# Four elementwise operations of a fused attention and FFN layer, moved from VectorE to GpSimd

**Profile.** One profiled execution on the slowest core, in us unless ns is written; L12 is line 12 of the kernel. 1 busy time (PEld: TensorE's weight loads), 2 busy tenths in 40 slices (PEclk: granted clock), 3 DMA queues, 4 the chain that ended last, 5 costly groups with the idle time before them and its releaser, 6 DMA issues.

```text
span 4397.0 us, 59625 instructions; the slowest of 8 cores (4380.8 to 4397.0 us)
## 1 busy us (share of the span) xinstructions
PE 3457.5 (79%) x19811; PEld 1670.7 (38%) x20160; DVE 1223.0 (28%) x2246; ACT 1981.5 (45%) x2896; POOL 131.2 (3%) x292
## 2 busy tenths in 40 slices
PE   1422388888889888888888898888888898889897
PEld 1221243443434343443434343434434343434342
DVE  0100132323333232324233332323242332323231
ACT  4322263545545353635445363636354463536251
POOL 1111000000000000000000000000000000000000
PEclk9655699999999999999999999999999999999997
DMA  6587544434343534434343435344343435344332
GB/s 153 115 136 121 156 131 141 147 120 161 111 156 115 171 116 153 139 121 158 118 152 126 146 118 180 118 142 149 118 162 115 155 110 171 115 134 142 125 127 79
DMA packets 276420, 596.39 MB, mean 136 GB/s; under 512 B 71072, under 2 KB 71072, under 8 KB 258720
## 3 DMA queue, kind: packets, MB, share of 16 engines
q1 hardware_dynamic: 236192, 464.63, 32.8%
q0 software_dynamic: 39936, 127.94, 10.8%
HBM read 558.92 MB, written 60.82 MB: 141 GB/s over the span
## 4 chain that ended last, share of the span: by engine, by line
PE 55%; DMA 13%; ACT 12%; issue 10%; DVE 9%; POOL 0%; DVEq 0%; ACTq 0%; SPq 0%; POOLq 0%
PE psB L510 11%; PE psB L527 11%; PE psA L487 8%; PE psA L553 7%; PE psB L553 6%; PE psA L679 5%; DMA WD<-wdT_s 4%; PE psA L599 3%; DVE STAT L445 3%; DMA wgT_s<-WGU 2%; DMA wuT_s<-WGU 2%; DVE GBUF L572 2%; ACT GBUF L374 2%; ACT GBUF L370 2%; ACT GBUF L568 2%
## 5 line engine op out<-in xcount | busy, mean ns | idle before, releaser
L487 PE MATMUL psA<-WA,XN 128*128 128x512 bf16 x3027 | 739.4, 403 | 221.4 <-DVE TM L455 158.8
L527 PE MATMUL psB<-XN,WGU 128*128 128x512 bf16 x3025 | 736.3, 385 | 34.1 <-ACT GBUF L568 29.7
L510 PE MATMUL psB<-XN,WGU 128*128 128x512 bf16 x2883 | 703.6, 382 | 20.9 <-PE psA L599 7.1
L487 PEld LDWEIGHTS psA<-WA,XN 128*128 128x128 bf16 x3072 | 310.7, 103 | 645.5 <-issue 338.3
L553 PE MATMUL psA<-WD,HID 128*128 128x512 bf16 x1504 | 401.3, 387 | 101.1 <-ACT XN L430 41.4
L535 DVE TENSOR_TENSOR HID<-psB,TSC 128x512 bf16<-128x512 f32 x384 | 262.6, 691 | 774.2 <-PE psB L527 388.5
L527 PEld LDWEIGHTS psB<-XN,WGU 128*128 128x128 bf16 x3072 | 302.3, 99 | 407.0 <-issue 62.5
L510 PEld LDWEIGHTS psB<-XN,WGU 128*128 128x128 bf16 x3072 | 284.9, 98 | 335.0 <-issue 23.0
L568 ACT ACTIVATE GBUF<-psA,CST 128x1024 f32<-128x1024 f32 x32 | 35.6, 1113 | 828.0 <-PE psB L553 782.8
L553 PE MATMUL psB<-WD,HID 128*128 128x512 bf16 x1504 | 401.5, 388 | 2.0 <-issue 0.4
L617 DVE TENSOR_TENSOR PT<-PT,EB 128x512 bf16<-128x512 bf16 x496 | 210.7, 426 | 485.7 <-ACT PT L612 462.9
(11 more groups left out here) (69 smaller groups left out, 2569.8 us busy)
## 6 DMA issues: line engine op xcount, KB each, us to landing
WGU<-wgT_s SPq DMA_DIRECT2D x384, 256.0 KB, 2.7
WGU<-wuT_s SPq DMA_DIRECT2D x384, 256.0 KB, 2.8
WD<-wdT_s SPq DMA_DIRECT2D x192, 512.0 KB, 3.7
XL<-x POOLq DMA_DIRECT2D x16, 2048.0 KB, 10.3
WA<-wkT_s SPq DMA_DIRECT2D x32, 1024.0 KB, 8.5
WA<-wvT_s SPq DMA_DIRECT2D x32, 1024.0 KB, 8.3
XE<-x POOLq DMA_DIRECT2D x16, 2048.0 KB, 10.2
WA<-wqT_s SPq DMA_DIRECT2D x32, 1024.0 KB, 6.1
```

What stands on the lines that cost most here:

```text
L487: last = e.matmul(psA[:, 512 * tc:512 * tc + 512], XN[p1][:, 512 * dc + 128 * tc:512 * dc + 128 * tc + 128], wap[:, 512 * dc:512 * dc + 51 ...
L510: last = e.matmul(psB[:, go:go + 512], gap[:, goff + 128 * dc:goff + 128 * dc + 128], XN[p][:, 512 * dc:512 * dc + 512], start=(dc == 0), ...
L527: last = e.matmul(psB[:, uo:uo + 512], uap[:, uoff + 128 * dc:uoff + 128 * dc + 128], XN[p][:, 512 * dc:512 * dc + 512], start=(dc == 0), ...
```

**Starting point.**

| what | before |
|---|---|
| measured times | 4406.64 and 4689.45 us (median 4548.04) |
| the profiled execution | 4398.51 us |
| its span on the slowest core | 4397.0 us (the eight cores: 4380.8 to 4397.0) |
| TensorE matmuls busy | 3457.5 us, 79% |
| ScalarE busy | 1981.5 us, 45% |
| VectorE busy | 1223.0 us, 28% |
| GpSimd busy | 131.2 us, 3% |
| mask multiplies on VectorE (L617) | 496 of 426 ns, 210.7 us |
| epilogue multiplies and adds (L572, L576) | 64 each of 1226 ns, 78.4 us each |
| LayerNorm adds (L409) | 64 of 1221 ns, 74.1 us |

**Task.**

```python
xn = layernorm(x)
q, k, v = l2norm(xn @ Wq.T), l2norm(xn @ Wk.T), xn @ Wv.T      # per head
a = softmax(q @ k.T + alibi, masked to rel = kpos - qpos < 0 or rel >= 128)
s = (a @ v) @ Wo.T
h = silu(xn @ (wg / 127).T) * (xn @ (wu / 127).T)
g = silu(h @ (wd / 127).T)
out = x + s * g
```

**Change tried.** Four operations are put on GpSimd's list instead of VectorE's: the addition of the mean term in `ln_apply`, the multiplication and the addition in `epilogue_tc`, and the multiplication of the exponentials by the mask table EB in `attn_qb`. Operands, shapes, types, buffers and the order of the program stay as they are. `ndma=0` tells the planner that the operation is not a transfer, so that GpSimd's own semaphore `gpc` counts it. GpSimd's list also holds the loads of `x` and the stores of the output.

```diff
@@ ln_apply
-                P.op("dve", (lambda e, tc=tc: e.tensor_tensor(
+                P.op("gp", (lambda e, tc=tc: e.tensor_tensor(
                     TM[:, 1024 * tc:1024 * (tc + 1)],
                     TM[:, 1024 * tc:1024 * (tc + 1)],
                     st(LNMR4 + tc).broadcast_to([128, 1024]), ALU.add)),
                     reads=[bLN1, bTM4[tc]], writes=[bTM4[tc]],
-                    tag=f"lnad{gt}_{tc}")
+                    tag=f"lnad{gt}_{tc}", ndma=0)
@@ epilogue_tc
-            P.op("dve", (lambda e, tc=tc: e.tensor_tensor(
+            P.op("gp", (lambda e, tc=tc: e.tensor_tensor(
                 GBUF[:, :], GBUF[:, :],
                 SBUF_S[:, 1024 * tc:1024 * tc + 1024], ALU.mult)),
-                reads=[bG, bSB4[tc]], writes=[bG], tag=f"sg{g}_{tc}")
-            P.op("dve", (lambda e, tc=tc: e.tensor_tensor(
+                reads=[bG, bSB4[tc]], writes=[bG], tag=f"sg{g}_{tc}", ndma=0)
+            P.op("gp", (lambda e, tc=tc: e.tensor_tensor(
                 XE[:, 1024 * tc:1024 * tc + 1024],
                 GBUF[:, :],
                 XE[:, 1024 * tc:1024 * tc + 1024], ALU.add)),
-                reads=[bG, bXE4[tc]], writes=[bXE4[tc]], tag=f"addx{g}_{tc}")
+                reads=[bG, bXE4[tc]], writes=[bXE4[tc]], tag=f"addx{g}_{tc}",
+                ndma=0)
@@ attn_qb
-                    P.op("dve", (lambda e, b=b, ci=ci: e.tensor_tensor(
+                    P.op("gp", (lambda e, b=b, ci=ci: e.tensor_tensor(
                         PT[:, 2048 * ci + 512 * b:2048 * ci + 512 * b + 512],
                         PT[:, 2048 * ci + 512 * b:2048 * ci + 512 * b + 512],
                         EB[:, 2048 * ci + 512 * b:2048 * ci + 512 * b + 512],
                         ALU.mult)),
                         reads=[bEB, bPT[ci][b]], writes=[bPT[ci][b]],
-                        tag=f"emul{g}_{qb}_{ci}_{b}")
+                        tag=f"emul{g}_{qb}_{ci}_{b}", ndma=0)
```

**Effect.** Slower: a run takes 6.7% more time than it did.

| | before | after |
|---|---|---|
| median of the timed executions | 4399.06 us (10) | 4755.83 us (13) |
| ratio of undisturbed executions | | 1.0671, 95% interval 1.0641 to 1.0701 |
| that ratio on 4399.06 us | | 4694 us, 295 us more |

The kernel became 6.7% slower. Its span went from 4390.7 to 4658.6 us, 268 us more.

A forecast was written before the change was run, and what follows sets the result against it. TensorE, working in order, was taken to set the pace; epilogue 86, attention 60 and LayerNorm 32 us sum to 178 us, so 4,398 becomes about 4,580. It predicted 4,585 us, 8 times in 10 between 4,490 and 4,740.

The forecast's parts named there:

- attention term: Products with V: at twice VectorE's time the fourth mask multiply comes about 1 us late, 60 times, 60 us.
- The path argument: TensorE sets the pace in order; buffers freed or filled late stop it at epilogue, attention and LayerNorm; 178 us in all.
- way to no slowdown: GpSimd works wide tiles as fast as VectorE, only the freed VectorE queue shows: about 4,370 us; within 2%: 0.10.
- GpSimd at 2.5 times VectorE's time: Upper bound of the ratio for the moved operations: the three places together add some 340 us.
- One ratio for all four operations: Every moved operation summed at twice VectorE's time, bounded between equal and 2.5 times; at 1.96 about 170 us.
- The epilogue term: Silus wait through one GBUF: 7.4 us more, VectorE gets back about 2 us; net 5.4 us in 16 tiles, 86 us.
- The LayerNorm term: Four adds take 4.63 us; twice that adds 4.6, half taken as hidden: 14 times, 32 us.

**Why the prediction was right, and its attention term too small.**

**The cause.** The kernel got slower mainly because TensorE, in attention, waits for the mask multiplies right before its products of the masked exponentials with V, and these multiplies take longer on GpSimd. With the mask multiplies alone on GpSimd the kernel was 3.83% slower (168 us of the 295); with only those of the first of two key blocks there, which have a whole FFN unit before anything waits for them, it was 0.06% slower, interval -0.22 to 0.34. The epilogue alone cost 2.15% (95 us), the LayerNorm add alone 0.29% (13 us, interval from below zero). The three parts make 276 us; each has an interval of 11 us or more to either side, so nothing shows that they worsen each other.

**The path argument held.** The prediction said that TensorE, in program order, is stopped at three places, by buffers that are freed or filled late, and that the price there is GpSimd's longer time. It named all three places and forecast 4,585 us in a range of 4,490 to 4,740; the ratio gives 4694. Its way to no slowdown, that GpSimd works wide tiles as fast as VectorE, is out: the moved operations take 1.55 to 2.70 times as long. But the sum was 178 us where 295 were measured, and the order of the terms was not right: it had the epilogue first (86 us) and attention second (60 us). The measured time is inside the range because its upper end allowed for GpSimd at 2.5 times VectorE's time; the 340 us given for that case are too many by the prediction's own steps, which make some 310 to 330.

**The term that was too small is attention: 60 us forecast, 168 measured.** The prediction put twice VectorE's time on every operation, so that the fourth mask would come about 1 us late in each of 60 blocks. The mask multiply takes 1152 ns against 426, 2.70 times, and four in a row take 4.48 us in place of 1.89, 2.37 times; by the prediction's own reckoning that is 1.6 us late, or 97 us. The products in fact are done 2.1 us later in each block (3.23 us from the first's start to the last's end, 2199.60 to 2202.83, with the masks alone moved, against 1.14), because the last quarter of them starts 0.25 us behind its mask and takes another 0.40: 60 times, 125 us. The rest of the loss stands behind these waits, and the prediction had no term for it: with the masks alone moved the gate matmuls of the FFN were busy for 759.6 us, 733.2 before, since behind 22 of 64 blocks eight of them took 3.04 to 3.58 us in place of 1.89. In one such stretch of the changed kernel the granted clock was 0.53, near its level of 1.2 GHz. The sum was 117 us too small in all: 108 in this term, 9 in the epilogue's, 19 too many in LayerNorm's, and 19 by which the three parts, measured alone, fall short of the whole.

One ratio for all four operations was part of it. For each element of a row VectorE took 0.83 ns in the bf16 mask multiply and 1.20 in the epilogue's fp32 multiply; GpSimd took 2.25 and 2.07. The operation that was the fastest on VectorE lost most. The Trainium skill, "VectorE: DVE Perf Modes", section "The perf-mode tier table", has VectorE's two-input operation at 1224 ns in bf16 and 2293 ns in fp32 for 2048 elements; this trace agrees in kind, with 426 ns for 512 in bf16 and 1226 ns for 1024 in fp32. The ratio that the prediction took from the Trainium skill, "GPSIMD Engine Reference", section "Elementwise — side-by-side cycle accounting", 1.96 for a fp32 add, agrees with the 1.91 of the epilogue's add, but is no price for the bf16 multiply.

**The epilogue term was about right, 86 us forecast and 95 measured, in part by luck.** Silu follows silu after 5.96 us in place of 3.86, so the fourth comes 6.3 us later, not the forecast 7.4. The next reduction on VectorE starts about 2.0 us sooner behind it, as forecast. What was not forecast made up for the difference: a maximum of 128x8 there takes 1.82 us where it took 0.17, some 25 us over the run. With a buffer for each quarter of the epilogue, and all work still on GpSimd, the ratio fell from 1.067 to 1.023, and TensorE's waits for the silus from 138 us to 20, so the loss does run through the one buffer; as these waits were 59 us before the change, part of that gain is not the change's.

**The LayerNorm term was too large: 32 us forecast, 13 measured, with an interval that holds both.** GpSimd takes 7.44 us for the four adds, not the 9.3 of twice VectorE's time, and only the last of four groups of transposes waits, 1.21 us. The prediction had half of the longer time hidden without a row for it; in the tile shown more than half of the 2.8 us is.

**What to carry to other kernels.**

Before work is moved to a slower engine, look at each place for the operation that is waited for last, and count the whole row of operations that the new engine does one behind the other up to it; in the first key block the same multiply was free within the interval, and with the second the move cost 168 us. Price each operation by itself: here the one that the old engine did fastest lost most. Where a chain runs through one buffer, more buffers can be worth more than a faster engine: they took 194 us off the changed kernel with GpSimd's work unchanged, which is more than the 95 us that the epilogue's move cost, as they also removed waits that stood before.

**What the runs showed of the hardware.**

- GpSimd's two-input operations took 2115 ns (a multiply of fp32 with bf16) and 2339 ns (an add in fp32) for rows of 1024 elements, and 1152 ns for rows of 512 bf16 elements: 2.07, 2.28 and 2.25 ns per element, so bf16 brought no gain here. With the second operand broadcast from one column, 1024 bf16 elements took 1892 ns.
- GpSimd and VectorE hold each other up in some operations. A maximum of 128x8 (172 ns in the median) took up to 1824 ns with the whole change, and up to 2558 ns with the whole change and four epilogue buffers, and the two shown (1.82 and 2.27 us) ended within 0.04 us of the GpSimd operation beside them. With mask multiplies on both engines VectorE's took up to 1290 ns, against 426 in the median, and GpSimd's up to 1341 ns, against 1152. VectorE's reductions from SBUF (677 ns) and its multiplies from PSUM (691 and 692 ns) kept their time. The Trainium skill, "SBUF — State Buffer", section "Who interferes with whom", says that a VectorE operation with two SBUF inputs contends with a GpSimd operation that reads SBUF, that one which uses both ports for a single input does too, with the one issued first keeping the other out for its whole length, and that a reduction never does. The rows agree on the mask multiplies and the reductions; which way of reading the maximum used, no row shows. How much of the epilogue's 95 us is due to this was not measured by itself.
